# A sort on TensorE and VectorE: the warm-up products between its groups taken out, its last group made in halves, its sum begun early

### Which function is being tuned?

```
x = x + 0.5 * ffn(layernorm(x));  x = x + attn(layernorm(x));  x = x + 0.5 * ffn(layernorm(x))

def ffn(x):                                # 8 experts, 128 -> 512 -> 128
    h   = mod(int(x[:, 0] + x[:, 1]), 8)   # the token's class
    sel = {h, mod(h + 1, 8)}               # each token uses two experts
    for e in range(8):
        y = relu(x @ W1[e] + b1[e]) @ W2[e] + b2[e]
        out += (e in sel) / 2 * y

def attn(x):                               # gates, a linear recurrence over the 512 steps of a batch row, a projection
    s[t] = lam[t] * s[t-1] + u[t]
```

### Which lines change?

Four things are changed in both sorts, as far as they apply.

- In the sort of ffn 1 the two blocks of 6 warm products between the groups are gone (`sort_warm`), and the block after the sort has 20 products instead of 30.
- The last group of 16 columns is made and multiplied in two halves of 8 (`PIECES`). VectorE writes one half of `onehot_a` and `onehot_b`, then the other, and TensorE waits for each half apart.
- The last group's products go to PSUM bank 1 instead of further columns of bank 7.
- A new semaphore, `perm_most`, is raised by the last product of the third group. VectorE waits for it, does offset, addition and sum for the first three groups, and then waits for `perm_ready` as before and adds the last group with three operations on 78 elements.

Two semaphores that served a share of GpSimd in the work (`sel_a`, `tok_by`), which was set to none, are replaced by one (`tok_ready`).

```diff
+        PIECES = [(g, 0, GRP) for g in range(NT // GRP - 1)] + [(NT // GRP - 1, 0, GRP // 2), (NT // GRP - 1, GRP // 2, GRP)]
...
-            sort_warm = (30, 6, 6, 0)
+            sort_warm = (30, 0, 0, 0)
...
+                last, starts = NT // GRP - 1, [(g, u) for g, u, _ in PIECES]
                 for t in range(NT):
                     g, u = t // GRP, t % GRP
...
                     if u == 0 and r == 1:
                         warm(sort_warm[g], 4)
-                    if u == 0:
-                        pe.wait_ge(sel_b, r * (NT // GRP) + g + 1)
...
-                    ins = nc.tensor.matmul(ps[:, 7, g * NB:(g + 1) * NB], onehot_b[:, g, :, u], onehot_a[:, g, :, u],
-                                           start=(t == 0), stop=(t == NT - 1), skip_group_check=True)
+                    if (g, u) in starts:
+                        pe.wait_ge(sel_b, r * len(PIECES) + starts.index((g, u)) + 1)
+                        pe.wait_ge(tok_ready, r * len(PIECES) + starts.index((g, u)) + 1)
+                    o = ps[:, 7, g * NB:(g + 1) * NB] if g < last else ps[:, 1, 0:NB]
+                    ins = nc.tensor.matmul(o, onehot_b[:, g, :, u], onehot_a[:, g, :, u],
+                                           start=(t == 0 or t == last * GRP), stop=(t == last * GRP - 1 or t == NT - 1),
+                                           skip_group_check=True)
+                    if t == last * GRP - 1:
+                        ins.then_inc(perm_most, 1)
                 ins.then_inc(perm_ready, 1)
...
             sort(1)
-            warm(30, 4)
+            warm(20, 4)
             ffn(1)
...
+                for g, u0, u1 in PIECES:
+                    s, w = slice(g * GRP + u0, g * GRP + u1), u1 - u0
+                    a, b = onehot_a[:, g, :, u0:u1], onehot_b[:, g, :, u0:u1]
+                    link(v.tensor_tensor(a, iota_rep[:, 0:NB, 0:w], a_h[:, None, s].to_broadcast([P, NB, w]), ALU.is_equal))
+                    v.tensor_tensor(a, a, tokid[:, None, s].to_broadcast([P, NB, w]), ALU.mult).then_inc(tok_ready, 1)
+                    v.tensor_tensor(b, iota_rep[:, :, 0:w], b_h[:, None, s].to_broadcast([P, P, w]),
                                     ALU.is_equal).then_inc(sel_b, 1)
 
+                last = NT // GRP - 1
+                dve.wait_ge(perm_most, r + 1)
+                gp = ps[:, 7, 0:last * NB].rearrange("p (g n) -> p g n", n=NB)
+                link(v.scalar_tensor_tensor(out=gm[:, 0:last], in0=gp, scalar=0.0, in1=goff[:, 0:last].rearrange(
+                    "p (g a) -> p g a", a=1).to_broadcast([P, last, NB]), op0=ALU.is_gt, op1=ALU.mult))
+                link(v.tensor_tensor(gm[:, 0:last], gm[:, 0:last], gp, ALU.add))
+                link(v.tensor_reduce(g_f[:], gm[:, 0:last].rearrange("p g n -> p n g"), AX.X, ALU.add))
                 dve.wait_ge(perm_ready, r + 1)
...
+                gp = ps[:, 1, 0:NB]
+                v.scalar_tensor_tensor(out=gm[:, last], in0=gp, scalar=0.0, in1=goff[:, last:last + 1].to_broadcast([P, NB]),
+                                       op0=ALU.is_gt, op1=ALU.mult)
+                link(v.tensor_tensor(g_f[:], g_f[:], gp, ALU.add))
+                link(v.tensor_tensor(g_f[:], g_f[:], gm[:, last], ALU.add))
                 v.tensor_copy(places[:, 0:NJ, 0:SUB], g_f[:].rearrange("p (j s) -> p j s", s=SUB)).then_inc(route_ready, 1)
```

More of the change, by code:

```diff
@@ L219, in macaron_kernel @@
         rank_ready = sem("rank_ready")
-        sel_a = sem("sel_a")
         sel_b = sem("sel_b")
-        tok_by = [sem("tok_by_pool"), sem("tok_by_dve")]
+        tok_ready = sem("tok_ready")
+        perm_most = sem("perm_most")
         perm_ready = sem("perm_ready")
@@ L286, in table @@
             return load
-        tok_pool = (0, 0)
+        PIECES = [(g, 0, GRP) for g in range(NT // GRP - 1)] + [(NT // GRP - 1, 0, GRP // 2), (NT // GRP - 1, GRP // 2, GRP)]
         def fused(v, link, out, tmp, in0, scalar, in1, op0, op1):
@@ L432, in _ @@
             pool.wait_ge(w_in[3], 16)
-            pool.wait_ge(sel_b, NT // GRP)
+            pool.wait_ge(sel_b, len(PIECES))
             g.tensor_tensor(b2t[:, 0:E - 1, :], b2r[:, 0:E - 1, :], b2r[:, 1:E, :], ALU.add)
@@ L446, in _ @@
                     middle()
[L447 to L451, removed]
                 dst = x1d if r == 0 else out.rearrange("b t d -> (b t) d")
@@ L930, in sort @@
                     dve.wait_ge(iota_ready, 1)
[L931 to L941, removed]
-                                    ALU.is_equal).then_inc(sel_b, 1)
@@ L944, in sort @@
-                dve.wait_ge(perm_ready, r + 1)
[L945 to L949, removed]
+                for g, u0, u1 in PIECES:
[4 more added lines that the diff above has]
+                    v.tensor_tensor(b, iota_rep[:, :, 0:w], b_h[:, None, s].to_broadcast([P, P, w]),
+                                    ALU.is_equal).then_inc(sel_b, 1)
```

### What does the profiler show before the change?

How to read it: one execution, slowest core, us unless ns; L and a number is a source line. 1 busy time by engine, 2 the same in 40 slices (tenths; PEclk the granted TensorE clock), 3 DMA queues, 4 the chain that set the end, 5 groups by cost and what they waited for, 6 DMA issues and landing times.

```text
span 634.1 us, 15601 instructions
## 1 busy us (share of the span) xinstructions
PE 560.7 (88%) x5193; PEld 470.6 (74%) x5193; DVE 450.9 (71%) x1022; ACT 316.7 (50%) x526; POOL 351.0 (55%) x436
## 2 busy tenths in 40 slices
PE   0289899999999999984799838999999999999994
PEld 0146699999999999971466626589999999999993
DVE  6894677777777777764876769377777777777773
ACT  2355555555555555520987400165555555555551
POOL 2043757777777677451006610437776777777635
PEclk9997999999999999995999969799999999999998
DMA  9997111111212212107303360111111111221200
GB/s 244 324 204 98 44 37 51 52 47 53 48 48 52 41 36 48 27 29 187 80 1 68 68 135 1 29 32 47 53 48 47 52 54 48 50 51 43 34 19 13
DMA packets 46426, 41.89 MB, mean 66 GB/s; under 512 B 6485, under 2 KB 39595, under 8 KB 46354
## 3 DMA queue, kind: packets, MB, share of 16 engines
q1 hardware_dynamic: 35378, 21.65, 15.4%
q0 software_dynamic: 9984, 18.81, 12.1%
q10 hardware_dynamic: 992, 0.44, 0.4%
HBM read 23.93 MB, written 18.74 MB: 67 GB/s over the span
## 4 chain that ended last, share of the span: by engine, by line
PE 75%; DVE 9%; issue 4%; ACT 3%; DMA 3%; POOL 3%; SPq 2%; POOLq 0%; DVEq 0%
PE ps L740 20%; PE ps L722 11%; PE ps L724 10%; PE ps L723 10%; PE ps L742 10%; PE ps L704 3%; PE ps L758 3%; PE ps L654 2%; SPq L343 2%; DMA X<-in_L_attn_x 1%; DVE X L1055 1%; DVE bn L1034 1%; PE ps L664 1%; POOL G L458 1%; PE ps L804 1%
## 5 line engine op out<-in xcount | busy, mean ns | idle before, releaser
L984 DVE SCALAR_TENSOR_TENSOR hlo<-ps,hhi 128x1024 f16<-128x1024 f32 x156 | 190.9, 1225 | 108.8 <-ACT hhi L563 108.8
L563 ACT ACTIVATE hhi<-ps 128x1024 f16<-128x1024 f32 x156 | 159.4, 1023 | 183.0 <-PE ps L724 183.0
L740 PE MATMUL ps<-w2s,hhi 128*128 x1248 | 222.1, 273 | 0.0
L742 PE MATMUL ps<-w2s,hlo 128*128 x1248 | 214.1, 219 | 0.0
L458 POOL DMA_INDIRECT G<-rows,places x156 | 155.5, 997 | 101.7 <-issue 49.4
L722 PE MATMUL ps<-xhi,w1s 128*128 128x256 f16 x624 | 170.3, 273 | 2.6 <-DVE xlo L979 2.1
L723 PE MATMUL ps<-xlo,w1s 128*128 128x256 f16 x624 | 170.2, 273 | 0.0
L724 PE MATMUL ps<-xhi,w1s 128*128 128x256 f16 x624 | 170.2, 273 | 0.0
L740 PEld LDWEIGHTS ps<-w2s,hhi 128*128 128x128 f16 x1248 | 121.8, 98 | 13.7
L742 PEld LDWEIGHTS ps<-w2s,hlo 128*128 128x128 f16 x1248 | 122.1, 98 | 1.7
L465 POOL DMA_INDIRECT out<-O,places x78 | 78.4, 1005 | 43.0 <-issue 33.2
(11 more groups left out here) (216 smaller groups left out, 517.6 us busy)
## 6 DMA issues: line engine op xcount, KB each, us to landing
rows<-X SPq DMA_DIRECT2D x2, 2080.0 KB, 22.9
rows<-X SPq DMA_DIRECT2D x4, 1040.0 KB, 7.4
X<-in_L_attn_x SPq DMA_DIRECT2D x8, 512.0 KB, 8.0
X<-x1d SPq DMA_DIRECT2D x8, 512.0 KB, 7.2
G<-rows,places POOLq DMA_INDIRECT x156, 2.6
w1r<-in_L_ffn_W SPq DMA_DIRECT2D x1, 2048.0 KB, 11.4
x1d<-O,places POOLq DMA_INDIRECT x78, 2.3
out<-O,places POOLq DMA_INDIRECT x78, 2.3
```

What stands on the lines that cost most here:

```text
L563: nc.scalar.activation(hhi[tile.k][e][:], H[e], ACT.Relu).then_inc(hi_done[e], 1)
L740: nc.tensor.matmul(Y[tile.k][:, s, :], hhi[tile.k][e][:, c, tok], w, start=first, stop=False, skip_group_check=True)
L742: ins = nc.tensor.matmul(Y[tile.k][:, s, 0:P], hlo[tile.k][e][:, c, tok], wh, start=False, stop=(e == 1 and c == CH - 1), skip_group_check ...
L984: v.scalar_tensor_tensor(out=hlo[tile.k][e][:], in0=H[e], scalar=0.0, in1=hhi[tile.k][e][:], op0=ALU.max, op1=ALU.subtract).then_inc(lo_do ...
```

### What were the times without the change?

| | |
|---|---|
| median of three runs | 633.6 us |
| the profiled execution | 635.86 us |
| its span, first to last instruction | 634.1 us |
| TensorE (PE) busy | 560.7 us, 88% of the span |
| VectorE (DVE) busy | 450.9 us, 71% |
| GpSimd (POOL) busy | 351.0 us, 55% |
| ScalarE (ACT) busy | 316.7 us, 50% |
| the chain that ended last, by engine | PE 75%, DVE 9%, issue 4%, ACT 3%, DMA 3%, POOL 3% |
| mean granted clock of TensorE | 0.964 of full speed |

### What was predicted before the run?

TensorE was taken to bound the kernel, the sort counting only through its start on the tiles. Gains of 2.18 + 2.16 us in ffn 1 and 0.1 in ffn 0 took 633.6 to 629.2 us, range 628.0 to 631.6.

### What happened to the run time?

The kernel now needs 0.53% less time.

The changed kernel takes 630.87 us (median of 8 runs, 628.15 to 631.58), the kernel before 633.96 us in the same comparison (8 runs, 632.18 to 634.28). The ratio is 0.9947 with a 95% interval of 0.9931 to 0.9963, so 2.3 to 4.4 us are gained and 3.4 us is the middle. I had forecast 629.2 us with a range of 628.0 to 631.6: direction and range were right, and my 4.4 us lie at the edge of what the times show. The path was not as I had it: in the profiled execution the transposes wait for xn, which I had named as a sign that the forecast is wrong.

A forecast was written before the change was run, and what follows sets the result against it.

The forecast's parts named there:

- my 4.4 us: Total forecast gain: 2.18 us from the groups and 2.16 us from the shorter block in ffn 1, 0.1 us in ffn 0.
- a sign that the forecast is wrong: Start of ffn 1's tiles: the forecast was to count as wrong if the first transposes wait for xn, the normalised tile.
- The mechanism: TensorE sets the time once tiles run; the sort counts only through TensorE's start on them, passed on one to one.
- The groups: Sort of ffn 1: without the blocks of 6 and with halves, selection ends at 397.64 instead of 399.82, 2.18 us earlier.
- The clock in the groups: Sort of ffn 1: selection products cost no more at the low clock (0.139 and 0.133 us), so missing warm products cost nothing.
- The block behind the sort: Ffn 1: 20 warm products instead of 30 save 2.16 us; the block lasts 6.76 us and ends at 404.40, 4.3 us earlier.
- the same low stretch: Warm block after ffn 1's sort: the clock returns as late as before, 4.82 us in, with 3.8 to 6.0 us allowed.
- TensorE stays the later one: Start of ffn 1's tiles: xn is done at 403.66, 0.7 us before TensorE's warm block ends, so the 4.3 us hold.
- The gathers as a bound: Rival, chance 0.10: ffn 1 gains only what the places gain, 3.3 us, giving 630.2 us.
- The sort of ffn 0: Places come some 1.1 us earlier, but tile 0 does not wait for them; gain 0.1 us, ends -0.4 and +0.5.
- the place I named: Ffn 0: a gather and VectorE's line 892 compete; if the gather goes first, by 0.07 us, about 0.1 us is won.

The follow-up runs named there:

- e1: Kernel before without the two blocks of 6 warm products between the groups of ffn 1, nothing else changed; ratio 0.9972, 1.8 us faster.
- e7: Changed kernel with the last group made whole instead of in halves; ratio 0.9935 to the kernel before, median 629.14 us.
- e9: Kernel before, unchanged, profiled a third time; first layer 1 of ffn 1 at 34.54 us behind oh.
- e11: Changed kernel, unchanged, profiled a second time; first layer 1 of ffn 1 at 29.35 us behind oh.
- e6: Changed kernel with the sum of the first three groups put behind the last product, in both sorts; ratio 0.9962 to the kernel before, 631.58 us.
- e8: Changed kernel with 12 instead of 20 warm products after the sort and the last addition writing places directly; ratio 0.9923 to the kernel before, 628.29 us.
- e12: The version with 12 warm products and direct places, also without the 30 warm products ahead of the first group; ratio 0.9929 to the kernel before, 628.15 us.
- e3: Changed kernel with all warm products back as before, leaving the halves and the early sum; ratio 0.9998 to the kernel before.

### Why was the prediction right, and where it was not?

**The mechanism.** The sort counts through TensorE's start on the tiles, one to one: right, the rest is 224.0 to 224.3 us in every profile.

**The groups.** I put 2.18 us on the end of the selection. It is 1.89 as VectorE sees it (23.67 to 21.78). Starts and spacing came out as worked out (390.17 and 392.87 less the 0.75 us by which oh is earlier, 0.149 us a product). Of the missing 0.3 us 0.2 are my own mixing of two ends: 399.82 is where the chain has the selection end, while 397.64 is counted by starts. By starts the next product of TensorE stood at 399.64 and stands at 396.92, which is 1.97 us counted from oh. The other 0.1 lies between that start and VectorE's operation, 0.21 us before (399.85) and 0.29 now (397.21). Both blocks alone gave 1.6 us (e1), and halving 0.3 (e7).

**The clock in the groups.** Right: selection products cost the same at 0.50. My 0.139 and 0.133 us were misread, since the counts of those stretches take in products that run across their edges; the spacing is 0.150 us at 0.50 and 0.148 at 1.00.

**The block behind the sort.** The step that failed. I wrote that the block ends 4.3 us earlier "for the same low stretch". The stretch was not the same: from the block's first product to the clock's return it was 3.31 us instead of 5.00, outside the 3.8 to 6.0 us I had allowed, and the block ended some 5.0 us earlier, counted from oh. This goes with the change and looks like more than chance. In all eight profiles without the blocks of 6 the clock falls inside the second group or earlier, and comes back 2.39 to 3.82 us into the block. With them and a fall in the last groups (four profiles) it is 5.00 to 5.32; in e9, where the clock fell early as well, 2.97. No experiment set the moment of the fall alone, so the cause is not shown.

So the sentence that hung on it, "TensorE stays the later one", failed in the profiled execution and held by a hair in the next: xn was ready at 403.25, 0.2 us behind the block's end at 403.03, and in e11 0.05 us before it. I had 0.7 us the other way, of which 0.4 is the later places (2.95 us earlier and not 3.3). The gathers as a bound was a rival with 0.10, and that is the way the profiled execution went. But its price of 3.3 us was wrong: the old transposes stood 1.6 us behind their xn, and with the places' 2.95 us the transposes gain 4.4. That my 4.4 us came out in this stretch by another path is luck.

**The sort of ffn 0.** I put 0.1 us. From its oh to its first layer 1 the six profiles with the old sort there take 37.0 to 38.2 us, the eight with the new one (in e6 without the early sum) 36.3 to 38.0. The scatter is larger than my bounds, and no shift shows. At the place I named, VectorE came first. These rows are from the changed kernel's timeline:

```profile
65.63 2.34 DVE L889 SCALAR_TENSOR_TENSOR w2s<-w2r,scl_i,w2s 128x2048 f16<-128x2048 f32 x1
65.94 2.85 POOL L453 DMA_INDIRECT G<-rows,places  x1 [0.30 <-issue]
```

The gather started 0.31 us behind line 889 (892 before) and ended at 68.79, 0.82 us after it, as both gathers did in the earlier trace rows; TensorE's idle time later was 0.57 us where it had been 0.47. So nothing was won there. Other profiles bear out that it hangs on which of the two starts first, to within some 0.1 us: a gather that started 0.03 us (e8) or 0.07 us (e12) behind line 889 took its usual 0.94 to 0.95 us, and one that started 0.11 us behind it (e7) took 3.05 and ended 0.82 us after it.

**The times.** The first trace of each kernel says 4.4 us in the stretch, and all six of them 4.7 in the mean (4.4 to 5.2 by pairs); the medians say 3.1 us, the ratio 2.3 to 4.4. What lies before oh of ffn 1 varies from 372.0 to 376.7 over the 14 profiles. With the new sort in ffn 0 the mean is 374.7, with the old one 374.9: no effect of the change shows there beside a scatter of 4.7 us, and a few runs cannot average that out. The two profiles of the changed kernel have oh at 375.4 and 376.2, above the mean. That this scatter is the whole of the missing 1 us and more is not shown.

### What carries over to other kernels?

Ask of each warm-up block what ends last behind it. In these runs a block that brought the clock back was worth its length up to the arrival of the data it covered; what lay beyond that, or between products that cost the same at either clock, was only length. Two cuts on parallel paths can be worth more together than alone (the early sum: nothing that the times could tell behind 30 warm products, 1.2 us in the traces behind 20), so price each with the other made. And take a term that hangs on the clock from several executions: the fall and the return came at different times, and where two paths end within 0.2 us of each other, one profile does not tell which ends last.

### What did the runs show that I had not expected?

With one order of work on TensorE the clock fell inside the last groups in three executions of the kernel before and inside the first block of 6 in a fourth, and not at all in the one execution of e3, whose VectorE part differs: 33.8 to 34.5 us and 31.3 in the same stretch. And ten warm products brought the clock back after 2.85 us only for it to fall 3.41 us later, while TensorE, busy for 0.87 us of these, waited for its data.
